# First attention: order of the Q projection, its copies, the exponentials and the turn, and the engine that scales one set of rows

## What was changed

TensorE projects Q of head n + 3 right behind the rows of head n + 1, and turns head n only between the FIRST and the SECOND extra work of the step, behind V's weighing. ScalarE takes the turned rows of the head before (n - 1) and Q's high part ahead of the exponentials. VectorE takes its part of the turned rows first, and Q's low part behind the maxima and ahead of the reciprocals. GpSimd scales all four blocks; VectorE's scaling of block 3 and its semaphore go. The V units, the turns of x and ctx and the per-batch work move to other heads to fit the new order.

```diff
@@ -242,7 +242,7 @@
         q_psum, q_hi, q_lo = sem("q_psum"), sem("q_hi"), sem("q_lo")
         k_psum, k_hi, k_lo = sem("k_psum"), sem("k_hi"), sem("k_lo")
         rows_psum, max_ready, exp_ready = sem("rows_psum"), sem("max_ready"), sem("exp_ready")
-        inv_ready, scaled, last_scaled = sem("inv_ready"), sem("scaled"), sem("last_scaled")
+        inv_ready, scaled = sem("inv_ready"), sem("scaled")
         turned_013, turned_2, taken_013, taken_2 = (sem(n) for n in ("turned_013", "turned_2", "taken_013", "taken_2"))
         z_psum, z_ready = sem("z_psum"), sem("z_ready")
         out_psum, bias_added, x_done = sem("out_psum"), sem("bias_added"), sem("x_done")
@@ -263,8 +263,8 @@
             return n // 2 - 1 if n % 2 == 0 and 2 <= n <= N else None
 
         FIRST, SECOND = 0, 1
-        V_AT = {(6, SECOND): 0, (7, FIRST): 1, (8, SECOND): 2, (10, SECOND): 3,
-                (12, SECOND): 4, (13, FIRST): 5, (14, SECOND): 6, (15, FIRST): 7}
+        V_AT = {(7, FIRST): (1, 0), (8, SECOND): (1, 1), (10, SECOND): (1, 2), (12, SECOND): (1, 3),
+                (13, FIRST): (1, 4), (14, SECOND): (1, 5), (15, FIRST): (1, 6), (0, SECOND): (0, 7)}
         OUT_AT = {(1, FIRST): (1, 1, 0), (3, FIRST): (1, 1, 1), (9, FIRST): (0, 0, 0), (11, FIRST): (0, 0, 1)}
         QUAD = NPAIR // 2
 
@@ -279,13 +279,16 @@
         def v_unit(n, place):
 
             i, h = n // H, n % H
-            return (i + 1, V_AT[h, place]) if n >= 0 and i + 1 < B and (h, place) in V_AT else None
+            if n < 0 or (h, place) not in V_AT:
+                return None
+            ahead, u = V_AT[h, place]
+            return (i + ahead, u) if 1 <= i + ahead < B else None
 
         def turns_x(n, place):
-            return n >= 0 and n // H + 1 < B and (n % H, place) == (9, SECOND)
+            return n >= 0 and n // H + 1 < B and (n % H, place) == (11, SECOND)
 
         def turns_ctx(n, place):
-            return n >= 0 and n // H + 1 < B and (n % H, place) == (5, FIRST)
+            return n >= 0 and n // H + 1 < B and (n % H, place) == (6, SECOND)
 
         @block.sync
         def _(sp):
@@ -338,8 +341,6 @@
             def scale_probs(n):
 
                 for k, blocks in enumerate(SETS):
-                    if k == 0:
-                        continue
                     pool.wait_ge(inv_ready, ALL_SETS * n + k + 1)
                     for qt in blocks:
                         part = row_probs[:, n % 2, PROBS_AT[qt]:PROBS_AT[qt] + (qt + 1) * P]
@@ -353,10 +354,10 @@
                 if is_head(n + 1):
                     scale_probs(n + 1)
                 if n >= 0 and i + 1 < B:
-                    if h == 5:
+                    if h == 7:
                         root(i + 1)
-                    if 9 <= h < 9 + TT:
-                        add_bias(i + 1, h - 9)
+                    if 11 <= h < 11 + TT:
+                        add_bias(i + 1, h - 11)
 
         @block.vector
         def _(dve):
@@ -395,6 +396,8 @@
             def ctx_big(i):
                 step.wait()
                 step(dve.tensor_scalar(scratch[4], scratch[2], FP8_MAX, None, ALU.is_gt))
+
+            def ctx_double(i):
                 step(dve.tensor_scalar(scratch[3], scratch[1], 2.0, None, ALU.mult))
 
             def ctx_join(i):
@@ -402,6 +405,8 @@
 
                     dve.wait_ge(turned_ctx, i)
                 step(dve.tensor_copy(ctxb[:, :], scratch[0]))
+
+            def ctx_choose(i):
                 step.wait()
                 dve.copy_predicated(ctxb[:, :], scratch[4], scratch[3]).then_inc(ctxb_ready, 1)
 
@@ -430,7 +435,8 @@
                     dve.wait_ge(turned_x, i)
                 dve.tensor_copy(xnb[:, :], xn8[:, :]).then_inc(xn_ready, 1)
 
-            stages_of_batch = (ctx_low, ctx_size, ctx_big, ctx_join, statistics, None, normalise, x_low, x_wide)
+            stages_of_batch = (ctx_low, ctx_size, ctx_big, ctx_double, ctx_join, ctx_choose, statistics, None,
+                               normalise, x_low, x_wide)
             for stage_of_batch in stages_of_batch:
                 if stage_of_batch:
                     stage_of_batch(0)
@@ -458,7 +464,7 @@
 
                 dve.wait_ge(exp_ready, TT * n + (1, 2, 4)[k])
                 if n >= 2:
-                    dve.wait_ge(scaled, (TT - 1) * (n - 1))
+                    dve.wait_ge(scaled, TT * (n - 1))
                 at = slice(min(SETS[k]), max(SETS[k]) + 1)
                 dve.reciprocal(sums_inv[:, n % 2, at], sums[:, n % 2, at]).then_inc(inv_ready, 1)
 
@@ -477,12 +483,6 @@
                                          scalar=bk[0:DH0, m % H:m % H + 1], in1=K1[0:DH0, m % SLOTS, :].bitcast(F32),
                                          op0=ALU.add, op1=ALU.subtract).then_inc(k_lo, 1)
 
-            def scale_last(n):
-
-                dve.wait_ge(inv_ready, ALL_SETS * n + 1)
-                part = row_probs[:, n % 2, PROBS_AT[3]:PROBS_AT[3] + S]
-                dve.tensor_scalar(part, part, sums_inv[:, n % 2, 3:4], None, ALU.mult).then_inc(last_scaled, 1)
-
             def add_out(i, quad, half):
 
                 dve.wait_ge(out_psum, 4 * i + 2 * quad + half + 1)
@@ -494,19 +494,18 @@
 
             dve.wait_ge(tables_ready, 3)
             for n, i, h in steps(-LEAD):
+                if is_head(n - 1):
+                    take_turned(n - 1)
                 if is_head(n + LEAD - 1) and n > -LEAD:
                     k_part(n + LEAD - 1)
                 if is_head(n + 1):
                     row_max(n + 1)
+                if is_head(n + LEAD):
+                    q_part(n + LEAD)
+                if is_head(n + 1):
                     invert_sums(n + 1, 0)
-                if is_head(n):
-                    take_turned(n)
-                if is_head(n + 1):
-                    scale_last(n + 1)
                     invert_sums(n + 1, 1)
                     invert_sums(n + 1, 2)
-                if is_head(n + LEAD):
-                    q_part(n + LEAD)
                 for place in (FIRST, SECOND):
                     if out_part(n, place):
                         add_out(*out_part(n, place))
@@ -690,8 +689,7 @@
 
             def turn_probs(n):
 
-                pe.wait_ge(scaled, (TT - 1) * (n + 1))
-                pe.wait_ge(last_scaled, n + 1)
+                pe.wait_ge(scaled, TT * (n + 1))
                 if n:
                     pe.wait_ge(taken_013, n)
                     pe.wait_ge(taken_2, n)
@@ -742,11 +740,11 @@
                     project_k(n + LEAD - 1)
                 if is_head(n + 1):
                     score_rows(n + 1)
-                if is_head(n):
-                    turn_probs(n)
                 if is_head(n + LEAD):
                     project_q(n + LEAD)
                 for place in (FIRST, SECOND):
+                    if place == SECOND and is_head(n):
+                        turn_probs(n)
                     if place == FIRST and pair_of(n) is not None:
                         pe.wait_ge(*out_taken)
                         weigh_v(pair_of(n))
@@ -761,10 +759,11 @@
                         out_taken = (ctxT_ready, i + 2)
                     if v_unit(n, place):
                         pe.wait_ge(*out_taken)
-                        if v_unit(n, place)[1] == 0:
-                            pe.wait_ge(ctxT_ready, i + 2)
-                        project_v(*v_unit(n, place))
-                        out_taken = (v_taken, 8 * (i + 1) + v_unit(n, place)[1] + 1)
+                        j, u = v_unit(n, place)
+                        if u == 0:
+                            pe.wait_ge(ctxT_ready, j + 1)
+                        project_v(j, u)
+                        out_taken = (v_taken, 8 * j + u + 1)
                     if out_part(n, place):
                         pe.wait_ge(*out_taken)
                         project_out(*out_part(n, place))
```

## The program it belongs to

```python
def _L0_xattn_ref(query_input, key_input, value_input, W_Q, W_K, W_V, W_O, b_Q, b_K, b_V, b_O):
    q = jnp.einsum('bpm,hmd->bphd', fp8_round(query_input), fp8_round(W_Q)) + b_Q
    k = jnp.einsum('bpm,hmd->bphd', fp8_round(key_input), fp8_round(W_K)) + b_K
    v = jnp.einsum('bpm,hmd->bphd', fp8_round(value_input), fp8_round(W_V)) + b_V
    scores = jnp.einsum('bqhd,bkhd->bhqk', q, k) / attn_scale
    causal = jnp.tril(jnp.ones((S, S), dtype=bool))
    scores = jnp.where(causal[None, None], scores, jnp.float32(IGNORE))
    pattern = jax.nn.softmax(scores, axis=-1)
    z = jnp.einsum('bkhd,bhqk->bqhd', v, pattern)
    return jnp.einsum('bqhd,hdm->bqm', z, W_O) + b_O
...
x = x + _L0_xattn_ref(_layernorm(x, axis=-1), ctx_1024, ctx_1024, L0_xattn_W_Q, ...)
x = x + _L0_ffn_ref(_layernorm(x, axis=-1), L0_ffn_rhs)
x = x + _L1_xattn_ref(_layernorm(x, axis=-1), ctx_1024, ctx_1024, mask_Bx1xSxS2_if1, ...)
x = x + _L1_ffn_ref(_layernorm(x, axis=-1), ...)
```

## Where the time went without the edit

| | |
|---|---|
| time, median of 3 | 2897.74 us (2896.6 to 2900.05) |
| profiled execution | 2896.83 us, span 2895.1 us |
| TensorE matmuls | 2380.9 us (82%) |
| VectorE | 1905.4 us (66%) |
| ScalarE | 1587.5 us (55%) |
| GpSimd | 914.1 us (32%) |
| mean granted TensorE clock | 0.932 of full speed |

### One profiled run, no edit

How to read it: one execution, slowest core, us unless ns; L and a number is a source line. 1 busy time by engine, 2 the same in 40 slices (tenths; PEclk the granted TensorE clock), 3 DMA queues, 4 the chain that set the end, 5 groups by cost and what they waited for, 6 DMA issues and landing times. The chain is left out here.

```text
span 2895.1 us, 46400 instructions
## 1 busy us (share of the span) xinstructions
PE 2380.9 (82%) x15766; PEld 1602.3 (55%) x15845; DVE 1905.4 (66%) x3658; ACT 1587.5 (55%) x2855; POOL 914.1 (32%) x1004
## 2 busy tenths in 40 slices
PE   1788888888888767559999966769999659999998
PEld 0566666666666644323333323335555448888887
DVE  5766767667666468458888846667777456666664
ACT  2666666666667523227777741136666344444543
POOL 2444444444444311111111111101333423544543
PEclk9999999999999977769999987879999869999999
DMA  4000000000000068233333301232222244444542
GB/s 97 15 1 16 16 1 15 16 1 8 1 1 1 12 181 249 99 131 113 97 108 100 91 23 59 73 92 73 72 77 66 64 114 135 147 152 141 152 138 61
DMA packets 178451, 217.78 MB, mean 75 GB/s; under 512 B 45343, under 2 KB 123424, under 8 KB 178240
## 3 DMA queue, kind: packets, MB, share of 16 engines
q1 hardware_dynamic: 162560, 181.16, 20.4%
q0 software_dynamic: 15680, 33.88, 4.7%
HBM read 156.16 MB, written 64.55 MB: 76 GB/s over the span
## 5 line engine op out<-in xcount | busy, mean ns | idle before, releaser
L346 POOL TENSOR_SCALAR l_row_probs<-l_row_probs,l_sums_inv 128x384 f32<-128x384 f32 (+2 forms) x384 | 369.9, 979 | 539.6 <-DVE l_sums_inv L463 539.6
L567 ACT ACTIVATE l_row_probs<-l_ps,l_minus_max 128x512 f32<-128x512 f32 (+3 forms) x512 | 262.9, 525 | 201.9 <-DVE l_minus_max L446 201.6
L1071 DVE TENSOR_REDUCE l_maxes<-l_ps 128x2 fp32r<-128x1024 f32 x256 | 311.3, 1221 | 65.7 <-PE l_ps L949 62.5
L1124 ACT ACTIVATE l_probs<-l_ps 128x1024 f32<-128x1024 f32 x256 | 258.0, 1022 | 92.2 <-PE l_ps L988 91.8
L686 PE MATMUL l_ps<-l_K,l_Q 128*128 128x256 f32 (+2 forms) x1024 | 267.9, 383 | 0.4 <-ACT l_row_probs L567 0.3
L1071 DVE TENSOR_REDUCE sa_maxes<-sa_ps 128x2 fp32r<-128x1024 f32 (+3 forms) x256 | 204.1, 821 | 80.4 <-PE sa_ps L957 80.3
L446 DVE TENSOR_REDUCE l_minus_max<-l_ps 128x1 f32<-128x512 f32 (+3 forms) x512 | 213.9, 472 | 3.2 <-PE l_ps L688 3.2
L1124 ACT ACTIVATE sa_probs<-sa_ps 128x1024 f32<-128x1024 f32 (+1 forms) x192 | 165.8, 878 | 82.8 <-PE sa_ps L997 82.8
L476 DVE SCALAR_TENSOR_TENSOR l_K<-l_ps,l_bk,l_K 64x512 fp32r<-64x512 f32 x128 | 95.0, 742 | 161.3 <-ACT l_K L582 151.7
L686 PEld LDWEIGHTS l_ps<-l_K,l_Q 128*128 128x128 f32 x1024 | 174.3, 202 | 26.3 <-issue 1.8
L702 PE MATMUL l_ps<-ident,l_row_probs 128*128 128x128 f32 x1280 | 168.3, 280 | 3.5 <-POOL l_row_probs L346 3.5
(11 more groups left out here) (368 smaller groups left out, 5852.3 us busy)
## 6 DMA issues: line engine op xcount, KB each, us to landing
ex_raw<-in_L_ffn_w_dram SPq DMA_DIRECT2D x171, 256.0 KB, 3.5
l_QS<-l_q SPq DMA_DIRECT2D x192, 64.0 KB, 2.2
l_KS<-l_k SPq DMA_DIRECT2D x192, 64.0 KB, 2.2
sa_QS<-sa_q SPq DMA_DIRECT2D x192, 64.0 KB, 2.2
l_v<-kv_V SPq DMA_DIRECT2D x8, 1024.0 KB, 4.3
l_V<-l_v SPq DMA_DIRECT2D x32, 256.0 KB, 2.5
sa_KS<-sa_k SPq DMA_DIRECT2D x192, 32.0 KB, 1.9
X<-in_x_dram SPq DMA_DIRECT2D x8, 512.0 KB, 5.1
```

The lines of the kernel that those rows point to most:

```text
L346: pool.tensor_scalar(part, part, sums_inv[:, n % 2, qt:qt + 1], None, ALU.mult).then_inc(scaled, 1)
L567: act.activation(row_probs[:, n % 2, to:to + w], ps[:, at:at + w], ACT.Exp, bias=minus_max[:, n % 2, qt:qt + 1], accum_out=sums[:, n % 2, ...
L1071: dve.tensor_reduce(self.maxes[:, n % 3, slot:slot + HALF + 1:HALF], ps[:, to:to + 2 * BANK].rearrange("p (e m) -> p e m", e=2)[:, :, off: ...
L1124: act.activation(self.probs[:, n % 4, :, to:to + w], ps[:, at:at + 2 * BANK].rearrange("p (e m) -> p e m", e=2)[:, :, 0:w], ACT.Exp, scale ...
```

## Timing with the edit

The edit saved 3.0% of the run time.

| | us |
|---|---|
| before, median of 4 | 2897.96 (2896.6 to 2900.05) |
| changed, median of 4 | 2810.14 (2807.59 to 2811.81) |
| ratio | 0.9696, 95% interval 0.9683 to 0.9708 |
| changed, profiled execution | 2807.59, span 2805.7 |

The kernel is 87.8 us faster. The page of the changed kernel (busy us, share of the span, instructions) shows that TensorE has the same work in a shorter span (2378.1 against 2380.9 us), and that GpSimd has 211 us more, the scaling that it took over from VectorE among it.

A forecast was written before the change was run, and what follows sets the result against it. TensorE's own work, 6.17 us a head, should bound most heads; with 0.45 us idle that gives 6.6 us, 0.7 less, times 128 heads 90 us. Likeliest 2808 us, range 2778 to 2852.

The forecast's parts named there:

- a ring of 6.3 us: Shared PSUM bank before the change: K projection, its evictions, maxima, about 2.0 us of exponentials, Q's evictions, next K projection.
- about 4.5: Shared PSUM bank after the change: the us left from K projection to K projection without maxima and exponentials.
- 1.15 us idle a head: TensorE in the first attention before the change: idle about 16% of the time, in heads of about 7.3 us.
- the 0.45: TensorE's us left idle a head after the change, for odd heads without output or V work and V units' waits.
- V units still wait for z: TensorE after the change: waits for the copy of z remain, within 0.45 us idle a head; no own size.
- ScalarE's order would cost something around short heads: Odd heads without output or V work: ScalarE's order and GpSimd need about 5 us against TensorE's 3.7.
- 7.3 and 6.6: First attention: us a head before and after the change, 0.7 us less.
- none from the clock: TensorE in the heads: granted clock read as 0.99 before; the forecast gain of 90 us has no clock term.
- 4.5 us for 1280 columns: GpSimd's scaling of all blocks, by width from 2.72 us for 768 columns; 5 us with contention, below 6.6 a head.
- the strongest way to the other side: GpSimd's scaling stretches to 6.5 us, turns wait and hold the next K projection: 7.5 us a head, 2,922 us; slower 0.08.
- counted at nothing: VectorE's scaling of the 512 wide row moves to GpSimd; no gain in us was given for VectorE.
- counted it as a help: ScalarE's 1.04 us copy of turned rows comes ahead, out of what follows the exponentials; no separate gain given.

## Review

### Why the prediction was right

Forecast were 2808 us (2778 to 2852), faster; measured were 2810.1 us against 2898.0 before, ratio 0.9696 (0.9683 to 0.9708).

**The main cause.** Q's two copies no longer wait for the exponentials: put back behind them, they alone took 60 of the 88 us away again. Nearly all of the 87.8 us come from TensorE's idle time in the loop over heads, which fell from 143.3 to 57.3 us. The projections of K and Q share one PSUM bank, and in the kernel before Q's copies out of it stood behind about 2 us of exponentials in ScalarE's order. The prediction read that as a ring of 6.3 us from a K projection to the end of Q's low part, which bounds the heads, and this step was right: the next K projection waited for Q's low part 51 times in 128 heads, 89.5 us in all, and in the changed kernel 10.0 us. In the head that the prediction read this from (K projection at 528.39 us) the ring did not bind, because a V unit (a piece of the next batch's V projection) waited longer, until 535.44 us, for the copy of z (the weighed rows of V, which ScalarE copies out of PSUM); it bound in short heads (no V weighing, no output part), such as the one before, where the K projection waited 2.26 us. Where the ring binds now it takes 4.6 us from K projection to K projection (486.90 to 491.49 us), forecast were about 4.5.

**What each part gave.** With Q's two copies alone put back behind the exponentials the changed kernel took 2870.1 us: 60 of the 88 us. That is their worth with all other parts in place, and not of the copies alone, since with the turn left early the kernel with the same copies was slower than the kernel before (3074.2 us, and 2953.5 with VectorE scaling its block again, against 2898.0). It is also not all waiting: in the loop 35.0 us were idle time and 27.3 us slower matmuls.

The other 28 are the net of the remaining parts: GpSimd's scaling alone, put into the kernel before, cost 12 us (2909.3), and from there the new places of the turn, the Q projection, the turned rows' copy, the V units and the per-batch work bring it to those 2870.1 us, 39 less. In that step TensorE's idle time falls by 54.8 us, most of it by the wait for the copy of z: 35.7 us, gone because V's weighing is now ahead of the turn and ScalarE copies z while TensorE turns. How the 39 us split among these parts, and what the V units and the per-batch work gave by their move to other heads, was not run and stays open.

**The size of it.** Predicted were 1.15 us idle a head, falling to 0.45, times 128 heads 90 us. Measured: 143.3 and 57.3 us over 128 heads are 1.12 and 0.45, and the loop is 90.8 us shorter. But the reasons given for the 0.45 were only half right. "V units still wait for z" failed: that wait is gone. That ScalarE's order would cost something around short heads was right, but it shows where the prediction did not look: the Q projection waits 35.9 us in the loop for K's low part. It needs K out of the shared bank, and behind a short head ScalarE comes late to K's high part, because it is still in that head's exponentials. The 0.45 was one allowance for all such waits and not a sum of priced ones, so that it came out to the second digit is luck. The level is a little off as well: over the whole loop a head took 7.15 us before and 6.44 after, forecast were 7.3 and 6.6; the difference, which gives the time, was right.

**The clock.** The prediction took all of the gain from idle time and none from the clock, and for this comparison that held: 86.0 of the loop's 90.8 us are idle time, 4.8 busy time (granted clock of the loop 0.98, then 1.00). It is not harmless in general. With Q's copies put back, the loop lost 35.0 us in waits and 27.3 us in slower matmuls: behind a wait of 2.09 us the granted clock was 0.58 over 3.7 us, a mean of the two levels that lies near 1.2 GHz, and it was 0.96 over the loop. The Trainium skill ("TensorE: Matmul & The Clock Gate", "What's actually happening") says that the clock is set by how busy TensorE has been lately, and this trace agrees in that the low stretch stands behind a wait. The kernel before had waits of up to 2.6 us at 0.98, so the same waits do not always bring it on.

**GpSimd.** Predicted were 4.5 us for 1280 columns, 5 with contention, hidden by the turn's later place. Measured: 577.2 us over 128 heads, 4.5 each, and TensorE waited only 9.6 us for it in the loop, in 12 heads. Where VectorE converts ctx meanwhile, the four took 5.21 in place of 4.26 us, and VectorE's second conversion 1.09 us, against 0.68 in the kernel before. The Trainium skill ("SBUF — State Buffer", "SBUF: two separate sides") says that VectorE and GpSimd share one pair of SBUF ports, and that a GpSimd instruction, or a VectorE one of the kinds that need the pair, holds it to its end while the other stands still. The stretched instructions on both sides agree with that, but no run here isolated it. That GpSimd's load was harmless is the turn's doing: with the turn put back ahead of the Q projection the kernel took 3074.2 us, 264 more, and TensorE waited 149.8 us for GpSimd. The prediction named a turn that waits for GpSimd as the strongest way to the other side, at 2922 us. It is a real danger, but by another route than it said: not by scalings stretched to 6.5 us (5.21 was the longest group seen), but by a ring that the early turn closes once the exponentials stand behind Q's copy, 8.7 us in the head looked at.

**VectorE.** Moving its 0.48 us scaling to GpSimd was counted at nothing, rightly: with VectorE scaling the block again the changed kernel took 2806.9 us, and the intervals of the two overlap. The move is no gain here, and put alone into the kernel before it was a loss of 12 us.

**The copy of the turned rows.** The prediction counted it as a help that it comes ahead of the exponentials. By itself it is none: put alone into the kernel before it gave 2919.2 us, 21 more, and the turn, still early, then waited 39.2 us for it. Of those 21 us 11.5 are shown as idle time; the rest stays open.

### What to carry to other kernels

In a loop of engines with fixed program orders, follow the ring through each shared buffer, and count as part of it everything that stands ahead in an engine's order, even if it needs nothing of the ring: here Q's two copies, moved ahead of 2 us of exponentials, were worth 60 us of 88. Such a reordering moves other dependences into new rings, so its parts are to be tried together: the whole change with the turn left early was 177 us slower than no change, and the turned rows' copy ahead with the turn left early 21 us slower. Whether a slower engine may take over work is decided by whether the work lies on the ring: the same scaling made 3 us off it and 121 us on it.

### What the runs showed of the hardware that was not expected

Waits of TensorE cost more than their own length where they bring its granted clock down: 35.0 us more idle time came with 27.3 us more busy time for the same instructions (granted clock of the loop 0.96 against 1.00). With the early turn it was worse, a busy time of 836.9 against 767.1 us at 0.94. It is not the sum of the waits that decides: with the early turn and VectorE's scaling TensorE was idle for 193.0 us of the loop, more than twice the 92.3 us with Q's copies late, and the clock stayed at 0.99. The length of single waits alone does not decide either: up to 2.7 us at 0.96, but up to 2.6 us at 0.98 in the kernel before. What brings the clock down here stays open.

GpSimd's scaling of 128 x 512 float32 by a column of factors took 1.56 us undisturbed (1.68 in the mean of 128) where VectorE's took 0.48 us, 3.3 times as long.
